# Attention front inside the loop: evictions by VectorE, items every second step, group 0's key copies issued by ScalarE

## Chip, core and metric

One NeuronCore of a Trainium2 chip runs the whole program. The metric is device time in microseconds, the median of several runs. A profile of one execution gives each instruction's start and duration and the clock granted to TensorE.

## What is computed

A macaron block over 2048 tokens of width 128, in float32: half a mixture-of-experts feed-forward, attention, half a feed-forward. Only the attention matters here (8 heads of 16 dimensions, one sequence):

```python
xn = (x - mu) * rsqrt(var + 1e-05) * ln_g + ln_b      # of an already normalised x
q, k, v = (heads of xn @ W.T for W in (Wq, Wk, Wv)); q, k = rope(q), rope(k)
attn = softmax(where(causal, q @ k.T / sqrt(d), -inf));   out = attn @ v
qp, kp = q[..., :3] @ head_dirs, k[..., :3] @ head_dirs
geo_attn = softmax(where(causal, qp[:, None] * kp[None, :], -inf))
out = out + head_scales * (geo_attn @ v - out)
x = x + out @ Wo.T
```

## The kernel before

The program runs a first feed-forward, then `attention`, then a second feed-forward. The attention is hand-scheduled: each engine has its own list of instructions, run in order, and semaphores link them.

**The loop.** `STEPS` has 160 steps, in the order of four query groups c of 512 tokens, then four pairs of heads, then the key tiles j (4(c + 1) of 128 keys). A pair and a group are a unit: 16 units of 4, 8, 12 or 16 steps. In a step TensorE multiplies the main scores (L910, with the causal mask L914) and the geometric ones (L931, mask L926) of two heads into one PSUM tensor; ScalarE takes two exponentials (L1124); TensorE multiplies the probabilities with the values (L989). TensorE is one step ahead with scores: in step s it does main scores of s + 1, the first item, values of s - 1, geometric scores of s + 1, then the other items of step s. Scores of a step wait for the exponentials of the step before.

**Items** are pieces of other work that share two PSUM banks in turn (`max_ps`): item n needs the bank that item n - 2 has left. Most are score maxima, needed ahead of each unit's softmax: a product (L949) that VectorE reduces (L1323, or L1329 on the diagonal). After a unit's last one, VectorE forms the negative maxima in three bfloat16 parts, TensorE turns them (`turn`, L952), VectorE copies them out, and SyncE stores them into `qt` (`store_shift`).

**The front** of group g makes queries, keys and values of 512 tokens out of further items: `x` (transposes of the normalised rows, L962), `q`, `k` (L965), `v` (L968), `dots` (products with the head directions, L972) and four `select` (L976), which lay the dots out for the geometric scores. Between them: VectorE applies the rope (`rope`, three operations), POOL adds (`add`), and query and key are split into three bfloat16 parts by ScalarE (`first_part`, `second_part`) and POOL (`first_rest`, `last_part`). VectorE takes the running maximum over the keys' dots (`largest`), ScalarE and POOL split the dots in three. SyncE copies the parts into `qt` and `kt`, six DMAs each (`lay`). `FRONT_BEGINS` gives the step from which a group's front counts, `front_items` the steps of its products, and `front(g, at)` ScalarE's work in the step `begins + at`. Group 0 and part of group 1 are made ahead of the loop (`BEGIN_ITEMS`). Who evicts an item is said by `by_scalar`: before, ScalarE takes x, v, dots and the query selections, VectorE the rest.

Of the kernel before, what the change touches and what calls it, by code (L numbers as in the profile page):

```python
# [754 lines left out]
FRONT_BEGINS = {1: -5, 2: 18, 3: 54}  # L755


def front_items(g):

    at = {1: ("x", g), 2: ("q", g), 3: ("k", g), 4: ("v", g), 5: ("dots", g)}  # L760
    for half in range(HALVES):
        for m in range(2):
            at[9 + 2 * half + m] = ("select", g, m, half)
    return at
# [6 lines left out]
def all_items():  # L771

    begin = [("x", 0), ("q", 0), ("k", 0), ("v", 0), ("x", 1), ("dots", 0), ("q", 1), ("k", 1), ("v", 1)] + selects(0) + plan([0, 1])
    steps = spread(plan(list(range(2, len(UNITS)))))
    for g, begins in FRONT_BEGINS.items():
        for at, item in front_items(g).items():
            if begins + at >= 0:
                steps[begins + at] = steps[begins + at] + [item]
    return begin, steps
# [9 lines left out]
def by_scalar(item):  # L789

    return item[0] in ("x", "v", "dots") or item[0] == "select" and item[2] == 0
# [7 lines left out]
def attend(k):  # L799
# [4 lines left out]
    with ExitStack() as ctx:  # L804
# [89 lines left out]
        def _(pe):  # L894
# [104 lines left out]
            for n in range(len(BEGIN_ITEMS)):  # L999
                run_item(n)  # L1000
            main_scores(0)
            geo_scores(0)
            for st in range(len(STEPS)):
# [17 lines left out]
        def _(act):  # L1021
# [56 lines left out]

            def front(g, at):
                if at == 1:  # L1080
                    columns_out(g)
                if at == 4:
                    v_out(g)
                    first_part(g, 0)
                if at == 5:
                    first_part(g, 1)
                    dots_out(g)
                if at == 6:
                    second_part(g, 0)
                if at == 7:  # L1090
                    second_part(g, 1)
                    dot_first(g)
                if at == 8:
                    dot_second(g)
                if at in (9, 11):
                    queries_out(g, (at - 9) // 2)
# [7 lines left out]
            first_part(0, 0)  # L1104
            first_part(0, 1)
            columns_out(1)
            second_part(0, 0)
            second_part(0, 1)
            dots_out(0)
            roots(2, slice(2 * GB, NT))  # L1110
            dot_first(0)
# [4 lines left out]
            first_part(1, 0)  # L1116
            s.activation(one[:], k.c("lane", 0, 1), ACT.Exp)
# [72 lines left out]
        def _(sp):  # L1190
# [5 lines left out]
            def lay(g):  # L1196

                for m, to in enumerate((k.qt, k.kt)):
                    sp.wait_ge(part2, 2 * g + m + 1)
                    for j, product in enumerate(PRODUCTS):  # L1200
                        sp.dma_start(to[j * D:(j + 1) * D, :, of_group(g)], parts[m][:, product[m]]).then_inc(laid[g], 16)
# [17 lines left out]
            for u in range(2, len(UNITS)):  # L1219
                for g in range(2, NG):  # L1220
                    begins = FRONT_BEGINS[g]
                    if g + 1 < NG and STEP_OF.get(("turn", u - 1), -1) < begins + 4 <= STEP_OF["turn", u]:
                        load_tables(g + 1)
                    if STEP_OF.get(("turn", u - 1), -1) < begins + 9 <= STEP_OF["turn", u]:
                        lay(g)
# [3 lines left out]
        def _(dve):  # L1229
# [81 lines left out]
            def run_item(n):  # L1311
# [27 lines left out]
                elif kind in ("q", "k"):  # L1339
                    rope(item[1], kind == "k", m)  # L1340
                else:
                    _, g, _, half = item
                    v.tensor_scalar(k.gk[:, half, of_group(g)], m, k.c("ones_rows"), None, ALU.add).then_inc(out_by_vector, 1)
# [30 lines left out]
            run_item(NUMBER["k", 0])  # L1374
            moments(2)
            moments(3)
            first_rest(0)
            first_rest(1)
# [9 lines left out]
            for st in range(len(STEPS)):  # L1388
# [9 lines left out]
                for g, at in fronts(st):  # L1398
                    if at == 6:
                        largest(g)  # L1400
# [131 lines left out]
```

## Time and profile before

| | |
|---|---|
| median of 3 runs | 717.03 us (716.77 to 717.62) |
| profiled execution: time, span | 713.51 us, 711.7 us |
| TensorE busy | 566.7 us, 80% |
| VectorE busy | 386.2 us, 54% |
| ScalarE busy | 385.0 us, 54% |
| POOL busy | 146.9 us, 21% |
| mean granted clock of TensorE | 0.854 |

Times of the trace are microseconds from the span's start. The granted clock is 1.00 at 2.4 GHz and 0.50 at 1.2 GHz; a value between is a mean over both. A busy TensorE is not one at its peak, since matmul ends are modelled, so the loop is read by its steps, two exponentials each, and by who waits for whom. The first exponential starts at 147.05 and the last at about 601.

### The profile page before, as it was taken

To read this page: it belongs to the slowest core of one execution; us is meant where nothing else is said; L and a number is where in the kernel's file an instruction comes from. 1 tells how busy PE (TensorE), PEld (TensorE's weight loads), DVE (VectorE), ACT (ScalarE), POOL (GpSimd) and SP (SyncE) were. 2 spreads that over 40 slices of the span, in tenths; PEclk is the share of its full clock that TensorE was granted. 3 is DMA by queue.
4 is the path that set the end of the run, shared out by engine and by line. 5 is a ranking of instruction groups with operands and counts; after the bars stand their busy time and mean duration, and the time that the engine had idled before them with its cause. 6 is when DMAs were issued, how large, how long until landed. Compare 5 with 4: busy or idle time off the path is not lost. (4 is left out here: it accounts for less than half of the span.)

```text
span 711.7 us, 10668 instructions
## 1 busy us (share of the span) xinstructions
PE 566.7 (80%) x3635; PEld 255.6 (36%) x3635; DVE 386.2 (54%) x1121; ACT 385.0 (54%) x636; POOL 146.9 (21%) x150
## 2 busy tenths in 40 slices
PE   3269916577888786999888899999999998544993
PEld 3269912122332221233322232332323221544993
DVE  4646648626685353576554566666566310644662
ACT  2146614234454153467636678778787887312662
POOL 1067735215000241000024000000000000004775
PEclk9999966555998666699977999999999999755998
DMA  9622133607000170000001500000000000421220
GB/s 277 156 43 55 41 107 65 84 1 90 2 1 0 31 87 3 0 1 2 1 1 28 62 2 1 1 1 2 1 1 1 2 1 0 118 61 32 52 50 19
DMA packets 30970, 26.41 MB, mean 37 GB/s; under 512 B 4390, under 2 KB 27343, under 8 KB 30915
## 3 DMA queue, kind: packets, MB, share of 16 engines
q1 hardware_dynamic: 27974, 20.52, 14.5%
q0 software_dynamic: 2944, 5.22, 3.4%
q8 instruction: 30, 0.49, 0.3%
q14 instruction: 22, 0.18, 0.1%
HBM read 15.07 MB, written 5.18 MB: 28 GB/s over the span
## 5 line engine op out<-in xcount | busy, mean ns | idle before, releaser
L1124 ACT ACTIVATE prob_a<-score_ps 128x1024 f32<-128x1024 f32 (+3 forms) x320 | 273.6, 895 | 103.2 <-PE score_ps L931 66.4
L1323 DVE TENSOR_REDUCE part_max<-max_ps 128x1 f32<-128x512 f32 x192 | 130.4, 689 | 97.8 <-PE max_ps L949 95.9
L989 PE MATMUL acc_ps<-prob_a,va 128*32 128x512 f32 (+3 forms) x1280 | 163.1, 583 | 0.1
L949 PE MATMUL max_ps<-kt,qt 96*128 96x512 bf16 (+2 forms) x320 | 118.5, 389 | 15.4 <-DVE part_max L1329 5.7
L910 PE MATMUL score_ps<-qt,kt 99*128 99x512 bf16 (+3 forms) x320 | 92.9, 374 | 24.7 <-ACT prob_a L1124 24.3
L1329 DVE CUSTOM_DVE_ANT_0 masked<-max_ps,cb 128x128 f32<-128x128 f32 (+3 forms) x128 | 61.3, 486 | 63.4 <-PE max_ps L949 63.1
L527 POOL DMA_INDIRECT rows_second<-rows_dram_second,gather_index_second x23 | 22.4, 975 | 262.4 <-DVE gather_index_second L481 255.7
L931 PE MATMUL score_ps<-gq,gk 15*128 15x512 bf16 (+3 forms) x320 | 60.3, 373 | 0.2 <-ACT prob_a L1124 0.2
L949 PEld LDWEIGHTS max_ps<-kt,qt 96*128 96x128 bf16 x320 | 29.9, 100 | 64.7 <-issue 29.5
L910 PEld LDWEIGHTS score_ps<-qt,kt 99*128 99x128 bf16 x320 | 28.4, 102 | 56.9 <-ACT prob_a L1124 36.1
L931 PEld LDWEIGHTS score_ps<-gq,gk 15*128 15x128 bf16 x320 | 15.2, 92 | 89.1 <-ACT prob_a L1124 59.0
L989 PEld LDWEIGHTS acc_ps<-prob_a,va 128*32 128x32 f32 x1280 | 26.2, 112 | 54.4 <-issue 39.4
L1150 POOL TENSOR_TENSOR roped<-roped,rest 128x512 f32<-128x512 f32 x8 | 10.5, 1314 | 168.1 <-DVE rest L1307 168.1
L564 ACT ACTIVATE hT_second<-banks_second,w_of_second 128x128 f32<-128x128 f32 x92 | 26.3, 369 | 14.0 <-PE banks_second L588 13.9
L564 ACT ACTIVATE hT_first<-banks_first,w_of_first 128x128 f32<-128x128 f32 x92 | 26.3, 369 | 13.7 <-PE banks_first L588 13.6
L1348 DVE COPY acc_rows<-acc_ps 128x512 f32<-128x512 f32 x16 | 11.0, 688 | 37.0 <-PE acc_ps L989 36.9
L527 POOL DMA_INDIRECT rows_first<-rows_dram_first,gather_index_first x23 | 22.5, 976 | 41.8 <-DVE gather_index_first L481 35.0
L588 PE MATMUL banks_second<-xn_col_second,w_of_second 128*128 128x128 f32 x184 | 26.4, 290 | 0.0
L588 PE MATMUL banks_first<-xn_col_first,w_of_first 128*128 128x128 f32 x184 | 26.1, 287 | 0.0
L597 PE MATMUL banks_second<-w_second,hT_second 128*128 x184 | 25.1, 281 | 0.7 <-ACT hT_second L564 0.7
L597 PE MATMUL banks_first<-w_first,hT_first 128*128 x184 | 24.5, 276 | 0.6 <-ACT hT_first L564 0.6
L539 POOL DMA_INDIRECT out_x<-y_second,scatter_index_second x23 | 23.3, 1012 | 7.0 <-issue 5.8
(244 smaller groups left out, 665.3 us busy)
## 6 DMA issues: line engine op xcount, KB each, us to landing
qt<-parts SPq DMA_DIRECT2D x24, 128.0 KB, 4.4
kt<-parts SPq DMA_DIRECT2D x24, 128.0 KB, 6.9
w<-in_W SPq DMA_DIRECT2D x8, 256.0 KB
w_first<-in_W SPq DMA_DIRECT2D x8, 256.0 KB, 5.1
rope_tables<-in_constants SPq DMA_DIRECT2D x4, 512.0 KB, 4.1
w_second<-in_W SPq DMA_DIRECT2D x8, 256.0 KB, 4.5
rows_dram_first<-x_rows SPq DMA_DIRECT2D x1, 1056.0 KB, 6.0
rows_dram_second<-x_rows SPq DMA_DIRECT2D x1, 1056.0 KB, 5.9
```

What stands on the lines that cost most here:

```text
L527: nc.gpsimd.indirect_dma_start(rows[:, b, :], None, rows_dram, at).then_inc(gathered[b % LANES], 16)
L539: nc.gpsimd.indirect_dma_start(x_dram, at, y[:, b, :], None, bounds_check=T - 1, oob_is_err=False).then_inc(y_stored, 16)
L564: last = nc.scalar.activation(hT[n][:, f, :], hid_ps[n][:, f, :], ACT.Silu, bias=w1[b % W1_AHEAD][:, F + f:F + f + 1])
L588: last = nc.tensor.matmul(hid_ps[n][:, f, :], w1[b % W1_AHEAD][:, f * P:(f + 1) * P], xnT[n][:], start=True, stop=True)
L597: last = nc.tensor.matmul(y_ps[n][:, 0:C], hT[n][:, f, :], w2[:, bass.ds(e * F + f * P, P)], start=(f == 0), stop=(f == KF - 1))
L910: last = nc.tensor.matmul(score_ps[:, MAIN, hd, off:], k.kt[:, pair * 2 + hd, j * P:(j + 1) * P], k.qt[:, pair * 2 + hd, q], start=True, s ...
L931: last = nc.tensor.matmul(score_ps[:, GEO, hd, off:], k.gk[own, h // 4, j * P:(j + 1) * P], k.gq[own, h // 4, q], start=not diagonal(st), ...
L949: last = nc.tensor.matmul(m[:, 0:width], k.qt[0:KQ, h, q0:q0 + P], k.kt[0:KQ, h, w * CH:w * CH + width], start=True, stop=True)
L989: last = nc.tensor.matmul(acc_ps[UNIT_OF[st] % 2][o:o + 32, off:], k.va[:, j, pair * 2 + hd, :], prob[st % SLOTS][:, kind, hd, off:], star ...
L1124: s.activation(prob[st % SLOTS][:, kind, :, off:], score_ps[:, kind, :, off:], ACT.Exp).then_inc(exp_done, 1)
L1323: v.tensor_reduce(row[:, DIAGONAL - c + w:DIAGONAL - c + w + 1], m, AX.X, ALU.max).then_inc(out_by_vector, 1)
L1329: v.tensor_tensor_reduce(masked[turn % 2][:, 0:width], m[:, 0:width], k.future(width), 1.0, -3e38, ALU.add, ALU.max, row[:, DIAGONAL:DIAGO ...
```

## The change

1. `by_scalar`: in groups 2 and 3 VectorE evicts x, v and dots, and query selections in all groups but the first. VectorE's `run_item` gets these evictions, and ScalarE's `front` loses them.
2. `front_items`: the five products come every second step (0, 2, 4, 6, 8), the selections at 14, 16, 18, 20. `FRONT_BEGINS` moves so that each group is ready for its first unit as before: the products of group 2 stand in steps 17 to 25 and 31 to 37 (they stood in 19 to 23 and 27 to 30), those of group 3 in steps 50 to 58 and 64 to 70 (55 to 59 and 63 to 66). Group 1's selections stand in steps 5, 7, 9 and 11.
3. ScalarE's casts in the loop follow: first parts at 4 and 6, second parts at 6 and 8, dots at 10 and 11. VectorE's running maximum comes at 9.
4. Ahead of the loop: group 1's dots product and its casts move out of the first steps, unit 0's turn comes right behind unit 0's maxima, and unit 1's turn behind the scores of step 0. ScalarE takes the first and second parts of group 0 in another order and issues the six copies of group 0's keys; SyncE keeps the queries.

```diff
-FRONT_BEGINS = {1: -5, 2: 18, 3: 54}
+FRONT_BEGINS = {1: -9, 2: 17, 3: 50}
...
-    at = {1: ("x", g), 2: ("q", g), 3: ("k", g), 4: ("v", g), 5: ("dots", g)}
-    for half in range(HALVES):
-        for m in range(2):
-            at[9 + 2 * half + m] = ("select", g, m, half)
+    at = {0: ("x", g), 2: ("q", g), 4: ("k", g), 6: ("v", g), 8: ("dots", g)}
+    for n, item in enumerate(selects(g)):
+        at[14 + 2 * n] = item
     return at
...
-    begin = [("x", 0), ("q", 0), ("k", 0), ("v", 0), ("x", 1), ("dots", 0), ("q", 1), ("k", 1), ("v", 1)] + selects(0) + plan([0, 1])
+    begin = [("x", 0), ("q", 0), ("k", 0), ("v", 0), ("x", 1), ("dots", 0), ("q", 1), ("k", 1), ("v", 1)] + selects(0)
+    begin += unit_items(0) + [("turn", 0), ("dots", 1)] + unit_items(1) + [("turn", 1)]
...
-    return item[0] in ("x", "v", "dots") or item[0] == "select" and item[2] == 0
+    return item[0] in ("x", "v", "dots") and item[1] < 2 or item[0] == "select" and item[1] == 0 and item[2] == 0
...
-            for n in range(len(BEGIN_ITEMS)):
+            for n in range(len(BEGIN_ITEMS) - 1):
                 run_item(n)
             main_scores(0)
             geo_scores(0)
+            run_item(len(BEGIN_ITEMS) - 1)
...
+            def lay_keys():
+
+                act.wait_ge(part2, 2)
+                for j, (_, b) in enumerate(PRODUCTS):
+                    s.dma_start(k.kt[j * D:(j + 1) * D, :, of_group(0)], parts[1][:, b]).then_inc(laid[0], 16)
+
             def front(g, at):
-                if at == 1:
-                    columns_out(g)
-                if at == 4:
-                    v_out(g)
-                    first_part(g, 0)
-                if at == 5:
-                    first_part(g, 1)
-                    dots_out(g)
-                if at == 6:
-                    second_part(g, 0)
-                if at == 7:
-                    second_part(g, 1)
+                if g > 1:
+                    if at in (4, 6):
+                        first_part(g, (at - 4) // 2)
+                    if at in (6, 8):
+                        second_part(g, (at - 6) // 2)
+                if at == 10:
                     dot_first(g)
-                if at == 8:
+                if at == 11:
                     dot_second(g)
-                if at in (9, 11):
-                    queries_out(g, (at - 9) // 2)
...
-                for m, to in enumerate((k.qt, k.kt)):
+                for m, to in enumerate((k.qt, k.kt) if g else (k.qt,)):
...
-                    if STEP_OF.get(("turn", u - 1), -1) < begins + 9 <= STEP_OF["turn", u]:
+                    if STEP_OF.get(("turn", u - 1), -1) < begins + 10 <= STEP_OF["turn", u]:
...
+                elif kind == "x":
+                    wait_ready(dve, ("v", item[1] - 1))
+                    v.tensor_scalar(xnT[:], m, k.gain[:], k.shift_in[:], ALU.mult, ALU.add).then_inc(out_by_vector, 1)
+                elif kind == "v":
+                    out = k.va[:, item[1] * GB:(item[1] + 1) * GB, :, 0:D].rearrange("p i h d -> p (i h) d")
+                    v.tensor_copy(out, m.rearrange("p (n d) -> p n d", d=D)).then_inc(out_by_vector, 1)
+                elif kind == "dots":
+                    dve.wait_ge(dot_part2, item[1])
+                    v.tensor_copy(dots[0:DOT_ROWS], m[0:DOT_ROWS]).then_inc(out_by_vector, 1)
...
-                    if at == 6:
+                    if at == 9:
                         largest(g)
```

The order that follows, on ScalarE where the front of group 2 is made. `prob_a` are the exponentials, `xnT_a` and `va` the evictions of x and v, `parts` the casts of query and key, `dots` the eviction of the dots. Before:

```order
L1124 ACTIVATE prob_a<-score_ps 128x2x384 x2
L1042 ACTIVATE xnT_a<-max_ps,ln_shift,gain 128x512
L1124 ACTIVATE prob_a<-score_ps 128x1024 x2
L1124 ACTIVATE prob_a<-score_ps 128x2x256 x2
L1124 ACTIVATE prob_a<-score_ps 128x1024 x2
L1047 COPY va<-max_ps 128x32x16
L1053 CAST parts<-roped 128x512
L1124 ACTIVATE prob_a<-score_ps 128x2x128 x2
L1053 CAST parts<-roped 128x512
L1063 COPY dots<-max_ps 48x512
```

The same place now (line numbers of the changed kernel, four higher for the exponentials and one higher for the casts):

```order
L1128 ACTIVATE prob_a<-score_ps 128x2x256 x2
L1054 CAST parts<-roped 128x512
L1128 ACTIVATE prob_a<-score_ps 128x1024 x2
L1128 ACTIVATE prob_a<-score_ps 128x2x128 x2
L1054 CAST parts<-roped 128x512
L1058 CAST parts<-rest 128x512
L1128 ACTIVATE prob_a<-score_ps 128x1024 x4
L1058 CAST parts<-rest 128x512
```

The three evictions out of `max_ps` are gone from between the exponentials, and the casts stand two steps apart, with one first part directly ahead of a second part.

On TensorE ahead of the loop, behind the maxima of unit 0 (L949 are maxima, L952 a turn, L972 the dots of group 1):

```order
 L952 MATMUL max_ps<-cb,shift_parts 24x128
-L949 MATMUL max_ps<-kt,qt 128x128
-L949 MATMUL max_ps<-kt,qt 128x256
-L949 MATMUL max_ps<-kt,qt 128x384
-L949 MATMUL max_ps<-kt,qt 128x512
+L972 MATMUL max_ps<-roped,dirs_of 48x512 x2
+L949 MATMUL max_ps<-kt,qt 128x128
+L949 MATMUL max_ps<-kt,qt 128x256
+L949 MATMUL max_ps<-kt,qt 128x384
+L949 MATMUL max_ps<-kt,qt 128x512
```

The dots product, which stood in step 0, is now between unit 0's turn and all eight maxima of unit 1, four of which stood ahead of that turn.

## Rows read from the trace of the kernel before

**Rows 1.** Windows, exponentials L1124 alone: us, ScalarE busy (count), granted clock, DMA share, GB/s
```profile
147.04:209.93 62.89, 23.98 (x34) 0.74 0.22 26
209.93:309.23 99.30, 35.56 (x42) 0.71 0.16 22
335.46:408.46 73.00, 36.01 (x43) 0.86 0.19 23
185.89:207.33 21.44, 11.27 (x16) 1.00 0.01 1
207.33:215.15 7.82, 6.07 (x6) 1.00 0.01 2
408.46:464.12 55.66, 43.82 (x51) 1.00 0.01 1
```

**Rows 2.** Waits of ScalarE, 210 to 309.2: us in total, times, longest us
```profile
ACT gq L1077 <- PE max_ps L976: 12.1, 2, 6.5
ACT dots L1063 <- PE max_ps L972: 7.8, 1, 7.8
...
ACT va L1047 <- PE max_ps L968: 7.0, 1, 7.0
ACT xnT_a L1042 <- PE max_ps L962: 3.5, 1, 3.5
ACT dot_parts L1069 <- DVE dots L1285: 3.1, 1, 3.1
```

**Rows 3.** Windows: PE, PEld, DVE, ACT, POOL busy (count), granted clock, DMA share, GB/s
```profile
218.00:222.00 4.00, 2.67 (x18) 0.86 (x16) 2.92 (x10) 0.92 (x2) 0.00 (x0) 1.00 0.00 0
222.00:226.00 4.00, 3.17 (x19) 0.89 (x19) 0.62 (x3) 2.77 (x4) 0.00 (x0) 0.72 0.00 0
226.00:230.00 4.00, 3.54 (x10) 1.10 (x13) 2.30 (x5) 0.42 (x1) 0.00 (x0) 0.50 0.00 0
230.00:234.00 4.00, 3.42 (x18) 0.89 (x14) 3.35 (x11) 1.63 (x2) 1.26 (x1) 0.93 0.00 0
```

**Rows 4.** Timeline (start, us, instruction), dots products at full and at half clock
```profile
114.52 1.91 PE L972 MATMUL max_ps<-roped,dirs_of 24*48 24x512 f32 x4
...
151.31 3.64 PE L972 MATMUL max_ps<-roped,dirs_of 24*48 24x512 f32 x4
```

**Rows 5.** Groups by line and form, 147 to 410: count, busy us, mean ns, idle before
```profile
L972 PE MATMUL max_ps<-roped,dirs_of 24*48 24x512 f32 x12 | 10.9, 1063 | 0.5 <-DVE part_max L1323 0.5
...
L965 PE MATMUL max_ps<-xnT_a,wqk 128*128 128x512 f32 x8 | 6.2, 872 | 1.4 <-DVE part_max L1323 0.8 <-DVE part_max L1329 0.6
...
L976 PE MATMUL max_ps<-dot_parts,cb 96*128 96x512 bf16 x12 | 5.5, 460 | 3.4 <-DVE part_max L1323 2.4 <-DVE part_max L1329 0.8
...
L1343 DVE TENSOR_SCALAR gk<-max_ps,cf 128x512 bf16<-128x512 f32 x6 | 4.5, 746 | 0.8 <-PE max_ps L976 0.6
L1284 DVE TENSOR_TENSOR_SCAN kd_upto<-dots,kd_carry 16x512 f32<-16x512 f32 x3 | 4.5, 1485 | 0.1
...
L1285 DVE SCALAR_TENSOR_TENSOR dots<-dots,kd_upto 16x512 f32<-16x512 f32 x3 | 2.8, 941 | 0.1
```

**Rows 6.** Timeline: copies of group 2, and first maxima that need keys
```profile
134.20 0.48 PE L949 MATMUL max_ps<-kt,qt 96*128 96x128 bf16 x2 [2.61 <-DMA kt<-parts]
...
253.81 3.88 SPq L1201 DMA_DIRECT2D qt<-parts  x6
257.74 3.85 SPq L1201 DMA_DIRECT2D kt<-parts  x6
...
268.81 0.59 PE L949 MATMUL max_ps<-kt,qt 96*128 96x512 bf16 x2 [1.59 <-DMA kt<-parts]
```

**Rows 7.** Timeline ahead of the loop: a copy, the last selection's eviction, a turn
```profile
126.42 0.59 ACT L1047 COPY va<-max_ps 128x512 f32<-128x512 f32 x1 [3.52 <-PE max_ps L968]
...
131.63 0.75 DVE L1343 TENSOR_SCALAR gk<-max_ps,cf 128x512 bf16<-128x512 f32 x1 [0.70 <-PE max_ps L976]
...
145.55 0.27 PE L952 MATMUL max_ps<-cb,shift_parts 128*24 128x128 bf16 x1 [1.91 <-DVE shift_parts L1295]
```

More of the change, by code:

```diff
@@ L1104, in _ @@
             first_part(0, 0)
+            second_part(0, 0)
             first_part(0, 1)
             columns_out(1)
-            second_part(0, 0)
             second_part(0, 1)
@@ L1110, in _ @@
             roots(2, slice(2 * GB, NT))
+            lay_keys()
             dot_first(0)
@@ L1116, in _ @@
             first_part(1, 0)
+            first_part(1, 1)
+            second_part(1, 0)
+            dots_out(1)
+            second_part(1, 1)
             s.activation(one[:], k.c("lane", 0, 1), ACT.Exp)
@@ L1221, in _ @@
                     begins = FRONT_BEGINS[g]
-                    if g + 1 < NG and STEP_OF.get(("turn", u - 1), -1) < begins + 4 <= STEP_OF["turn", u]:
+                    if g + 1 < NG and STEP_OF.get(("turn", u - 1), -1) < begins + 5 <= STEP_OF["turn", u]:
                         load_tables(g + 1)
-                    if STEP_OF.get(("turn", u - 1), -1) < begins + 9 <= STEP_OF["turn", u]:
+                    if STEP_OF.get(("turn", u - 1), -1) < begins + 10 <= STEP_OF["turn", u]:
                         lay(g)
@@ L1340, in run_item @@
                     rope(item[1], kind == "k", m)
-                else:
-                    _, g, _, half = item
-                    v.tensor_scalar(k.gk[:, half, of_group(g)], m, k.c("ones_rows"), None, ALU.add).then_inc(out_by_vector, 1)
+                elif kind == "x":
[7 more added lines that the diff above has]
+                    v.tensor_copy(dots[0:DOT_ROWS], m[0:DOT_ROWS]).then_inc(out_by_vector, 1)
+                elif item[2]:
+                    v.tensor_scalar(k.gk[:, item[3], of_group(item[1])], m, k.c("ones_rows"), None, ALU.add).then_inc(out_by_vector, 1)
+                else:
+                    v.tensor_copy(k.gq[:, item[3], of_group(item[1])], m).then_inc(out_by_vector, 1)
             def acc_to_rows(u):
@@ L1374, in _ @@
             run_item(NUMBER["k", 0])
+            first_rest(0)
             moments(2)
+            first_rest(1)
             moments(3)
-            first_rest(0)
-            first_rest(1)
             variances(slice(2 * GB, NT))
```

## The prediction

> **What bounds the kernel now.** I first read the page's clock row and its slices, then cut the attention loop into stretches, then read who waits for whom in them. The loop has 160 steps, and two exponentials on ScalarE (L1124) belong to each, so their count gives the steps of a stretch. [rows 1] shows three quiet stretches at a granted clock of 1.00, the 2.4 GHz level: steps 8 to 15 (16 exponentials in 21.44 us, 2.68 us a step), steps 16 to 18 (6 in 7.82, 2.61), steps 71 to 95 (50 and a cut one in 55.66, 2.23). The three stretches in which a group's front (layernorm columns to keys) is made are slower: steps 0 to 16 take 62.89 us at a mean clock of 0.74, steps 17 to 37 take 99.30 at 0.71, steps 50 to 70 take 73.00 at 0.86. At the quiet rates 17, 21 and 21 steps would be 45.6, 54.8 and 46.8 us. The excess is 17.3 + 44.5 + 26.2 = 88 us, and that is all that this change can act on in the loop.
>
> [rows 2] says who makes it in the middle stretch: ScalarE, which runs in order, stood 12.1, 7.8, 7.0, 3.5 and 3.1 us before the front's copies, 33.5 in all, and the exponentials of the next step stood behind each copy. A copy at the end of step s needs a product that TensorE makes only after it has finished the scores of step s + 1; the next scores then need the exponential that ScalarE is holding back. The second part of the excess is the clock. [rows 3]: TensorE was busy 2.67 of 4 us, and the granted clock went from 1.00 through 0.72 to 0.50 and back to 0.93 within some 10 us. A mean of 0.74 over 62.89 us is 2 x 0.26 x 62.89 = 33 us at 1.2 GHz; likewise 58 us and 20 us in the other two. What that costs stands in [rows 4]: the four dots products took 1.91 us at the full clock and 3.64 at the half one, so a busy TensorE loses about half of the low time: up to 55 of the 88 us. Waits and clock overlap, so the two are not added.
>
> **The change, part by part.** *Evictions move to VectorE.* For groups 2 and 3 the copies of x, v, dots and query selections leave ScalarE, for group 1 the query selections. ScalarE keeps only casts whose inputs come from POOL and VectorE. The waits of [rows 2] before L1042, L1047, L1063 and L1077 (30.4 of 33.5) have no instruction left that could make them. VectorE gets five evictions a group at 0.75 us [rows 5], 3.7 us, in stretches of 60 us and more. They are cheap as work. What costs is order: a rope (three operations, the same before and after) and the running maximum (1.49 + 0.94 us, [rows 5]) stand ahead of score maxima, and TensorE has only two banks for items. That existed before, under the low clock; now it can show. I take 1.2, 3.3 and 2 us for the three stretches, between 0 (covered by TensorE's scores and values) and 5 each (twice the running maximum).
>
> *Every second step.* The chain x, q, k, v, dots gets 8 steps instead of 4, and the selections 6 instead of 3, so a POOL addition or subtraction has two steps before TensorE wants it. The products themselves stay: dots, q and k, and selections are 10.9/3 + 6.2/2 + 5.5/3 = 8.6 us a group in [rows 5], at mixed clocks; scaled by 1.91 over 10.9/3 they are 4.5, and I put them at 6 with v and x's transposes. The quiet rates hold none of it, so I add 6 to each of the later two stretches and 1 to the first, which keeps only selections (bounds 0, hidden in TensorE's gaps, and 10).
>
> *Waits that stay.* ScalarE's first dots cast still follows the running maximum by one step (it was 6 and 7, it is 9 and 10), so its 3.1 us of [rows 2] stays. At step begins + 6 a second cast now follows the first directly and needs a POOL subtraction; I give it 1.4 (bounds 0 and 3.1). Together 4.5 us in group 2, and 3 in group 3, where VectorE is less loaded.
>
> *The keys of group 2.* The maxima of the first unit of group 2 still begin in step 27, and they need all 12 copies. In the trace their first issue was at 253.81, the keys' at 257.74, and TensorE started at 268.81 after 1.59 us of waiting [rows 6]: 11.1 us from the keys' issue. Now the keys' last part is ready at the end of step 25, two steps of about 3.6 us before the product that wants it. 11.1 less 7.2 leaves 3.9; I take 3, since the queries' copies go earlier than before, with 0 and 6 as bounds. Group 3 has twelve steps of room and waits for nothing.
>
> *Ahead of the loop.* ScalarE issues group 0's key copies, behind a square root and ahead of a cast. SyncE needed 3.85 us for six [rows 6]; ScalarE stood idle 3.52 us before L1047 shortly after [rows 7], and the selections wait for that copy's chain, so I cost the issue at 0 (without that cover 3.9). TensorE waited 2.61 us for these keys, until 134.20 [rows 6]. The last selection's eviction ended at 131.63 + 0.75 [rows 7], the next bound, so at most 1.8 us come back. By the Trainium skill (DMA: Bandwidth & Descriptors, section "Issuing engines are not separate DMA queues") copies issued from two engines share the same DMA engines and save only time of issue. By that rule the gain would be nearer 0, and the sum 1.8 us longer; the trace leans that way, since all twelve copies were issued in 7.8 us but landed after 15.0. Group 1's dots products now stand ahead of unit 1's maxima: 3.64 us at the half clock [rows 4]. Against it, turn 1 moves behind the first step's scores, and TensorE had stood 1.91 us for it [rows 7]. 3.6 - 1.8 - 1.9 is 0; bounds -3 and +4. In return ScalarE's copy of these dots and three casts leave steps 0 to 3. SyncE's queue keeps its order but for group 3, whose copies go ahead of one more store of the shifts, long before it is due.
>
> **Sum.** Low clock in the first stretch: 33 us now; a recovery as in [rows 3] would be 7. The loop still begins at the half clock, so I take 20, the middle, which costs 10. In the second I take two falls, 12 us, cost 6; in the third one, 6 us, cost 3.
> - Steps 0 to 16: 45.6 + 1 + 1.2 + 10 = 57.8, from 62.9: -5.1.
> - Steps 17 to 37: 54.8 + 6 + 3.3 + 4.5 + 3 + 6 = 77.6, from 99.3: -21.7.
> - Steps 50 to 70: 46.8 + 6 + 2 + 3 + 3 = 60.8, from 73.0: -12.2.
> - Ahead of the loop: 0.
>
> That is -39 us: the profiled execution's 713.5 becomes 674.5. It lies 3.5 below the median of the runs shown, 717.0, so the median becomes 678.
>
> **The rivals.** *The front hides wholly.* The waits left fall away (4.5 + 3), so do the keys' (3), VectorE's order (6.5) and the falls of the later stretches (9): another -26, 652. For it: ScalarE keeps few instructions of a front, and every one has two steps for its input but one. Against it: that one, the dots cast, and with it each group still has a running maximum that ScalarE waits for.
>
> *The clock keeps dropping.* Shorter waits remain, but each still brings the clock down: low time 30 us in the first stretch, 40 in the second, 20 in the third. That is 52 us more than I assumed, at a half: +26, 704. [rows 3] speaks for it: 4 us with TensorE busy 2.67 were enough to bring the clock to 0.50 soon after. Against it: steps 8 to 18 kept 1.00 [rows 1], with the same short waits for banks as any other step. [...]
>
> *TensorE stays at 1.2 GHz through the fronts: slower.* If VectorE becomes the bound of each front step, TensorE idles a little in all of them, and the three stretches of 17, 21 and 21 steps, now spread over more steps, run wholly low. Their low time would be some 57.8 + 77.6 + 60.8 = 196 us in length where I assumed 38; were 160 low, that is 122 more, at a half +61: 739. The point from which it decides: my gain of 39 is used up when the low time passes 38 + 78 = 116 us; before it was 111. Against it: VectorE's added 3.7 us a group is a twentieth of such a stretch.
>
> *The evictions don't do what they say:* if ScalarE's waits only change their name, to casts that wait on POOL, the stretches keep the excess, and the time stays within a few us of 717. For it there is only the second cast at begins + 6.
>
> **How the numbers follow.** 55% for the forecast's band (660 to 692), 16% for the hidden front, 19% for the dropping clock, 6% for slower, 4% for no change to speak of, split between a little faster and within 0.2% (1.4 us, about what a measurement of this kernel can tell from no change). The range takes in the first three: 652 to 704. Faster 0.92, same 0.02, slower 0.06.
>
> **What would show it.** In the profile after: no ScalarE wait for front products in the loop beyond the running maximum's; 21 steps of group 2 in 70 to 85 us and of group 3 in 57 to 65; a mean clock above 0.85 in the first and 0.95 in the later two; TensorE waiting about 3 us for group 2's keys; the first exponential within 4 us of 147. It is wrong if the clock of steps 17 to 37 stays near 0.7, if VectorE is busy over 85% there, or if the wait for keys in step 27 passes 6 us.

## The result and the profile after

| | before | after |
|---|---|---|
| median | 716.9 us (716.2 to 717.62) | **677.42 us** (671.11 to 681.25) |
| ratio | | 0.942, interval 0.9334 to 0.9506 |
| profiled execution: time, span | 713.51, 711.7 us | 680.72, 678.9 us |
| TensorE, VectorE, ScalarE busy | 566.7, 386.2, 385.0 us | 551.8, 395.0, 380.0 us |
| mean granted clock | 0.854 | 0.880 |

The median is 39.5 us lower, where 39 were predicted. Some executions fall into a slower state (of after's four, the one of 681.25 us): ratios here and below leave these out, medians and ranges hold all runs. The two profiled executions are only 32.8 us apart: this one of after lies 3.3 us above its median, the one of before 3.4 below. The loop is read by its steps again, two exponentials each (L1128 now). Windows of after at the starts of steps 0, 17, 38, 50 and 71, exponentials alone; columns are length, ScalarE busy (count), granted clock, DMA share, GB/s:

```profile
148.11:203.48 55.37, 24.04 (x34) 0.82 0.25 30
203.48:287.38 83.90, 36.12 (x42) 0.80 0.17 26
287.38:318.49 31.11, 19.86 (x24) 0.83 0.00 1
318.49:375.37 56.88, 36.32 (x43) 1.00 0.24 29
375.38:566.82 191.44, 156.42 (x176) 1.00 0.01 1
```

Against [rows 1] the three fronts take 7.5, 15.4 and 16.1 us less, the steps 38 to 49, which hold no front, 4.9 more (they took 26.22), the quiet rest 0.4 more, and the loop begins 1.07 us later. The first line is where the loop begins at the half clock; the third is the surprise, a low clock in steps that the change doesn't touch.

**ScalarE's waits.** Those of after in steps 17 to 37, then in steps 50 to 70 (total, times, longest); rows that wait for scores are left out:

```profile
ACT parts L1054 <- POOL roped L1154: 2.9, 2, 1.7
ACT dot_parts L1070 <- DVE dots L1289: 2.9, 1, 2.9
ACT parts L1058 <- POOL rest L1158: 0.5, 1, 0.5
```

```profile
ACT dot_parts L1070 <- DVE dots L1289: 2.1, 1, 2.1
ACT parts L1054 <- POOL roped L1154: 1.0, 2, 0.5
ACT parts L1058 <- POOL rest L1158: 0.5, 1, 0.5
```

The four waits for front products that headed [rows 2] are gone, 30.4 us of them. What is left is 6.3 and 3.6 us, for the running maximum and for POOL.

**TensorE's clock.** Windows of after around steps 23 to 29 (PE, PEld, DVE, ACT, POOL busy with counts, granted clock, DMA share, GB/s), to be read beside [rows 3]:

```profile
222.00:226.00 4.00, 2.91 (x22) 1.22 (x23) 3.65 (x12) 0.77 (x2) 0.48 (x1) 1.00 0.01 2
226.00:230.00 4.00, 3.92 (x16) 0.54 (x14) 1.39 (x5) 2.69 (x4) 4.00 (x4) 0.55 0.48 137
...
254.00:258.00 4.00, 0.86 (x6) 0.51 (x6) 3.83 (x10) 2.25 (x4) 2.52 (x4) 0.89 0.00 0
258.00:262.00 4.00, 4.00 (x18) 0.87 (x17) 1.42 (x5) 0.60 (x1) 4.00 (x6) 0.50 0.00 0
```

Twice a stretch in which VectorE is full (3.65 and 3.83 of 4 us) and TensorE is not (2.91 and 0.86) stands ahead of a fall to 0.50. The engine that TensorE waits for there has changed: it was ScalarE, it is VectorE. That these stretches make the falls is not shown by their standing ahead of them; the last section comes back to it. In the loop the clock was low to 154.7, then from 164.9 to 178.6, 226.4 to 250.3, 257.1 to 263.9 and 284.4 to 298.0; in steps 50 to 70, where 6 us were assumed, it never fell.

**VectorE's order in steps 26 to 28.** Timelines of after (start, us, instruction, idle time before it), TensorE, then VectorE, then POOL:

```profile
252.38 0.39 PE L949 MATMUL max_ps<-kt,qt 96*128 96x512 bf16 x1
255.26 0.39 PE L949 MATMUL max_ps<-kt,qt 96*128 96x512 bf16 x1 [2.49 <-DVE part_max L1333]
...
257.86 0.29 PE L949 MATMUL max_ps<-kt,qt 96*128 96x128 bf16 x1 [1.87 <-DVE part_max L1327]
```

```profile
250.59 1.27 DVE L1288 TENSOR_TENSOR_SCAN kd_upto<-dots,kd_carry 16x512 f32<-16x512 f32 x1
251.89 0.68 DVE L1289 SCALAR_TENSOR_TENSOR dots<-dots,kd_upto 16x512 f32<-16x512 f32 x1
...
253.44 1.15 DVE L1376 TENSOR_TENSOR mixed<-scaled 128x128 f32<-128x128 f32 x1
...
255.85 1.15 DVE L1298 CAST shift_parts<-shift 128x8 bf16<-128x8 f32 x1
```

```profile
253.30 1.15 POOL L1167 TENSOR_TENSOR dots<-dots,dot_parts 32x512 f32<-32x512 f32 x1 [14.95 <-ACT dot_parts L1070]
255.82 1.15 POOL L1172 TENSOR_TENSOR dot_parts<-dots,dot_parts 32x512 bf16<-32x512 f32 x1 [1.38 <-ACT dot_parts L1074]
```

The running maximum (1.27 + 0.68), the mix of a finished unit and the end of another stand together ahead of a score maximum, and TensorE stops for 2.49 and 1.87 us. Two of VectorE's operations take 1.15 us there that take 0.29 and 0.17 elsewhere; more on that at the end.

**The keys.** SyncE's queue in after, and TensorE in step 5:

```profile
152.02 3.84 SPq L1205 DMA_DIRECT2D qt<-parts  x6
155.90 3.84 SPq L1205 DMA_DIRECT2D kt<-parts  x6
```

```profile
163.43 0.39 PE L949 MATMUL max_ps<-kt,qt 96*128 96x512 bf16 x1
167.05 0.58 PE L949 MATMUL max_ps<-kt,qt 96*128 96x512 bf16 x1 [3.23 <-DMA kt<-parts]
```

A wait of 3.23 us for keys is there, but for those of group 1, not of group 2. The maxima of group 2's first unit began at 252.38 (shown above) without any wait for keys, where [rows 6] has 1.59.

**Ahead of the loop.** ScalarE's queue, then TensorE in after, beside [rows 6, 7]:

```profile
120.43 3.93 ACTq L1084 DMA_DIRECT2D kt<-parts  x6
124.40 0.62 ACT L1070 CAST dot_parts<-dots 32x512 bf16<-32x512 f32 x1 [3.76 <-issue]
126.56 0.58 ACT L1048 COPY va<-max_ps 128x512 f32<-128x512 f32 x1 [1.54 <-PE max_ps L968]
```

```profile
132.80 0.48 PE L949 MATMUL max_ps<-kt,qt 96*128 96x128 bf16 x2 [0.85 <-DMA kt<-parts]
...
138.65 0.27 PE L952 MATMUL max_ps<-cb,shift_parts 128*24 128x128 bf16 x1 [1.90 <-DVE shift_parts L1299]
138.85 3.65 PE L972 MATMUL max_ps<-roped,dirs_of 24*48 24x512 f32 x4
```

ScalarE's six issues took 3.93 us and held its first dots cast to 124.40, but the copy behind it began at 126.56, where it was 126.42: the wait before that copy shrank from 3.52 to 1.54 us, so the issue cost nothing there. Unit 0's maxima start 1.40 us earlier, at 132.80. The wait of 1.91 us before turn 1 [rows 7] has gone and come back as 1.90 us before turn 0, since the dots product now stands behind that turn.

### The profile page after: what moved, and what is told of

Same layout as the page of the kernel before. It is cut to its first block and busy times, and to the rows that moved or that the text cites. A ratio compares the mean times of both kernels' runs of the same rounds, so it can differ in the third digit from the quotient of the medians.

```text
span 678.9 us, 10667 instructions
## 1 busy us (share of the span) xinstructions
PE 551.8 (81%) x3635; PEld 254.2 (37%) x3635; DVE 395.0 (58%) x1133; ACT 380.0 (56%) x624; POOL 145.9 (21%) x150
## 5 line engine op out<-in xcount | busy, mean ns | idle before, releaser
L1128 ACT ACTIVATE prob_a<-score_ps 128x1024 f32<-128x1024 f32 (+3 forms) x320 | 274.7, 894 | 127.6 <-PE score_ps L931 72.6
L989 PE MATMUL acc_ps<-prob_a,va 128*32 128x512 f32 (+3 forms) x1280 | 159.3, 571 | 0.1
L949 PE MATMUL max_ps<-kt,qt 96*128 96x512 bf16 (+2 forms) x320 | 115.9, 380 | 18.5 <-DVE part_max L1333 6.5
L910 PE MATMUL score_ps<-qt,kt 99*128 99x512 bf16 (+3 forms) x320 | 90.3, 365 | 5.3 <-ACT prob_a L1128 4.8
L949 PEld LDWEIGHTS max_ps<-kt,qt 96*128 96x128 bf16 x320 | 29.4, 99 | 69.6 <-issue 27.7
L989 PEld LDWEIGHTS acc_ps<-prob_a,va 128*32 128x32 f32 x1280 | 26.0, 111 | 51.0 <-issue 39.5
L910 PEld LDWEIGHTS score_ps<-qt,kt 99*128 99x128 bf16 x320 | 29.2, 101 | 30.4 <-ACT prob_a L1128 12.6
L564 ACT ACTIVATE hT_first<-banks_first,w_of_first 128x128 f32<-128x128 f32 x92 | 26.3, 368 | 13.5 <-PE banks_first L588 13.3
L564 ACT ACTIVATE hT_second<-banks_second,w_of_second 128x128 f32<-128x128 f32 x92 | 26.3, 368 | 13.5 <-PE banks_second L588 13.3
```

What stands on the lines that cost most here:

```text
L564: last = nc.scalar.activation(hT[n][:, f, :], hid_ps[n][:, f, :], ACT.Silu, bias=w1[b % W1_AHEAD][:, F + f:F + f + 1])
L910: last = nc.tensor.matmul(score_ps[:, MAIN, hd, off:], k.kt[:, pair * 2 + hd, j * P:(j + 1) * P], k.qt[:, pair * 2 + hd, q], start=True, s ...
L949: last = nc.tensor.matmul(m[:, 0:width], k.qt[0:KQ, h, q0:q0 + P], k.kt[0:KQ, h, w * CH:w * CH + width], start=True, stop=True)
L989: last = nc.tensor.matmul(acc_ps[UNIT_OF[st] % 2][o:o + 32, off:], k.va[:, j, pair * 2 + hd, :], prob[st % SLOTS][:, kind, hd, off:], star ...
L1128: s.activation(prob[st % SLOTS][:, kind, :, off:], score_ps[:, kind, :, off:], ACT.Exp).then_inc(exp_done, 1)
```

## The experiments

Ten kernels, each timed beside the kernel before (its median 717.62 us beside the first four of the table, 719.3 beside the next four, 717.89 beside the last two). For each, the length of the stretches (steps) in its profiled run, and in brackets the us in it at the half clock, summed from the granted clock:

| kernel | median us (range) | ratio | 0–16 | 17–37 | 38–49 | 50–70 |
|---|---|---|---|---|---|---|
| before | 716.9 (716.2–717.62) | 1 | 62.9 (32) | 99.3 (58) | 26.2 (0) | 73.0 (21) |
| after | 677.42 (671.11–681.25) | 0.942 | 55.4 (20) | 83.9 (34) | 31.1 (11) | 56.9 (0) |
| evict_only | 686.49 (678.92–694.77) | 0.9524 | 67.0 (46) | 78.6 (24) | 26.2 (0) | 65.8 (24) |
| scalar_evicts | 706.37 (705.3–706.72) | 0.9872 | 57.6 (26) | 95.2 (42) | 28.0 (3) | 67.7 (8) |
| keys_by_sync | 676.48 (671.66–681.72) | 0.9431 | 55.4 (20) | 83.9 (34) | 31.1 (11) | 56.7 (0) |
| group1_first | 668.77 (663.09–675.48) | 0.9345 | 48.3 (8) | 75.9 (17) | 26.7 (0) | 58.0 (3) |
| group2_earlier | 668.36 (664.61–672.4) | 0.9342 | 52.6 (23) | 78.8 (17) | 26.4 (0) | 58.3 (7) |
| dots_later | **661.78** (656.19–664.12) | 0.9238 | 52.9 (23) | 73.4 (10) | 26.7 (0) | 55.1 (0) |
| both | 668.63 (666.43–672.88) | 0.9376 | 49.4 (10) | 81.3 (21) | 26.4 (0) | 55.1 (0) |
| after_again | 670.04 (668.37–676.95) | 0.9395 | 54.4 (18) | 75.7 (13) | 34.3 (18) | 58.0 (3) |
| turn_covered | 669.12 (666.92–672.62) | 0.9409 | 54.2 (18) | 75.8 (13) | 31.1 (11) | 56.9 (0) |
| covered_best | 661.6 (658.57–671.16) | 0.9286 | 52.7 (23) | 76.2 (17) | 26.7 (0) | 55.1 (0) |

**Evictions alone (evict_only).** The kernel before, with only the evictions moved (VectorE's `run_item` as in the change):

```diff
-    return item[0] in ("x", "v", "dots") or item[0] == "select" and item[2] == 0
+    return item[0] in ("x", "v", "dots") and item[1] < 2 or item[0] == "select" and item[1] == 0 and item[2] == 0
...
-                if at == 1:
-                    columns_out(g)
                 if at == 4:
-                    v_out(g)
                     first_part(g, 0)
                 if at == 5:
                     first_part(g, 1)
-                    dots_out(g)
+                    if g < 2:
+                        dots_out(g)
...
-                if at in (9, 11):
-                    queries_out(g, (at - 9) // 2)
```

> The kernel before with one part of the change alone: VectorE evicts x, v and dots of groups 2 and 3 and the query selections of groups 1 to 3, in the old steps, one product a step. Theory (ScalarE's in-order copies held the exponentials back): the waits of 7.8, 7.0, 12.1 and 3.5 us before the copies go, and most of the gain is here: 690 to 700 us, steps 17 to 37 in 85 to 92 us. Rival (the chain x, q, k, v, dots is too tight at one product a step, whoever evicts): the waits move to TensorE and VectorE, and the time stays above 708.

It came to 686.49 us, below the 690 to 700 expected: 31 of the changed kernel's 40. The waits for the moved copies are gone; of the four only the one before the copy of group 1's dots is left, which stays on ScalarE (5.5 us). Steps 17 to 37 took 78.6 us, between the two profiles of after (83.9, and 75.7 in after_again).

**Everything but that (scalar_evicts).** The changed kernel, with the evictions on ScalarE again:

```diff
-    return item[0] in ("x", "v", "dots") and item[1] < 2 or item[0] == "select" and item[1] == 0 and item[2] == 0
+    return item[0] in ("x", "v", "dots") or item[0] == "select" and item[2] == 0
...
+                    if at == 0:
+                        columns_out(g)
+                    if at == 6:
+                        v_out(g)
...
+                    if at == 8:
+                        dots_out(g)
...
+                if at in (14, 18):
+                    queries_out(g, (at - 14) // 4)
```

> The changed kernel with its evictions given back to ScalarE: products still every second step, same begin, same key copies by ScalarE, but ScalarE copies x, v, dots and the query selections again, each behind the exponentials of the product's step. Theory (in-order copies are the cause): every such copy still waits for a product that comes after the next step's scores, so ScalarE waits 20 us or more in all for them in steps 17 to 37, the clock of that stretch stays at 0.75 or below, and the time is 695 to 712. Rival (the spacing is what counts): within 8 us of the changed kernel's 677.

706.37 us, so spacing and start alone bring 11. The clock of steps 17 to 37 was 0.78, a little above the 0.75 expected. ScalarE's waits of this kernel in steps 17 to 37:

```profile
ACT dots L1064 <- PE max_ps L972: 8.3, 1, 8.3
ACT gq L1078 <- PE max_ps L976: 7.3, 2, 3.8
...
ACT va L1048 <- PE max_ps L968: 5.3, 1, 5.3
ACT xnT_a L1043 <- PE max_ps L962: 3.3, 1, 3.3
```

The list of [rows 2] is back, 24.2 us, though the items stand two steps apart. So it is not their distance but the copy's place among the exponentials that makes ScalarE wait. By the ratios, 4.8 per cent for the evictions and 1.3 for the rest stand against 5.8 for the whole (6.0 in after_again): the two parts add within the spread.

**Who issues the keys (keys_by_sync).** The changed kernel, SyncE issues group 0's keys as before:

```diff
-            lay_keys()
...
-                for m, to in enumerate((k.qt, k.kt) if g else (k.qt,)):
+                for m, to in enumerate((k.qt, k.kt)):
```

> The changed kernel with group 0's key copies back on SyncE, behind the six of the queries. Theory (the transfers set the end, not their issue, and the selections end at about 132 in any case): TensorE starts unit 0's maxima 0 to 1 us later than the changed kernel's 132.80, and the time is that of the changed kernel within its spread, 671 to 681. Rival (a second issuing engine brings the keys earlier): TensorE starts at 134 or later, and what the changed kernel gained there, 1.4 us, is lost.

676.48 us, the same. TensorE began unit 0's maxima 0.16 us later, once the offset of 0.80 us of this trace is taken off (133.76 against 132.80; its first selection already stands at 130.07, against 129.27). So the 1.40 us at 132.80 come from the other order of the splitting: in both kernels SyncE begins the queries' copies about 2 us earlier than before (117.18 in after, 117.99 here with the offset, 119.14 before). This is what the rule of the Trainium skill that the prediction weighed (DMA: Bandwidth & Descriptors, section "Issuing engines are not separate DMA queues") would have, and the trace agrees: 0.16 us for a second issuing engine.

**Turn 0 uncovered (turn_covered).** The changed kernel, with one item moved:

```diff
-    begin += unit_items(0) + [("turn", 0), ("dots", 1)] + unit_items(1) + [("turn", 1)]
+    begin += unit_items(0) + [("dots", 1), ("turn", 0)] + unit_items(1) + [("turn", 1)]
```

> The changed kernel with one item moved ahead of the loop: group 1's dots product stands between unit 0's maxima and unit 0's turn, not behind the turn. Theory (the start came out 1.07 us late since unit 0's end on VectorE, from the last maximum to the shift's parts, lost its cover and TensorE stood 1.90 us before turn 0): that wait goes, the dots product of 3.65 us covers it, and the stretch from unit 0's first maximum (132.80) to the first exponential (148.12), 15.3 us, becomes 13.4. Rival (VectorE's reductions of unit 1 pace what follows, and the wait only moves behind the turn): 15 us or more. The loop is the same in both, so the median stays within the spread of the changed kernel, 663 to 680.

TensorE in this kernel:

```profile
133.30 0.48 PE L949 MATMUL max_ps<-kt,qt 96*128 96x128 bf16 x2 [0.99 <-DMA kt<-parts]
...
137.19 3.65 PE L972 MATMUL max_ps<-roped,dirs_of 24*48 24x512 f32 x4
140.76 0.28 PE L952 MATMUL max_ps<-cb,shift_parts 128*24 128x128 bf16 x1
```

No wait is left before the turn, and the first exponential comes at 146.59: 13.3 us behind unit 0's first maximum, where it was 15.3. The missed 1.07 us of the start was this uncovered end of unit 0.

**Group 1's copies first (group1_first).** The changed kernel, one line of SyncE's queue moved:

```diff
             store_shift(0)
-            store_shift(1)
             lay(1)
+            store_shift(1)
```

> The changed kernel with SyncE's copies of group 1 ahead of the store of unit 1's shifts instead of behind it. In the profile of the changed kernel TensorE waits 3.23 us in step 5 for group 1's keys, issued from 155.90 on, and the clock falls at 164.9 and comes back at 178.6. Theory (that wait made the fall): keys are issued by about 149, the wait is gone, the low clock after step 4 is gone or under 4 us, and the time falls by 3 + 13.7 / 2 = 10 us, to 664 to 670. Rival (the fall comes from VectorE's order in those steps, the wait only hides it): the wait goes but the clock still falls between steps 4 and 9, and the gain is 0 to 3 us. Against both: the store of unit 1's shifts now stands behind twelve copies, and step 4's scores could wait for it.

The keys' issue went from 155.90 to 146.85, the wait of 3.23 us and the fall from 164.9 to 178.6 are gone, and steps 0 to 16 took 48.3 us (7.1 less). Behind unit 1's shifts the copies had stood for nothing that they needed. group2_earlier, dots_later, both and covered_best keep this line; their steps 0 to 16 took 49.4 to 52.9 us, as the loop's first low clock lasts longer in most of them, against 54.2 to 55.4 in the four profiles with after's order. The median alone, 668.77 us, does not show the gain: after itself came to 677.42 and, timed again, to 670.04.

**Group 2 a step earlier (group2_earlier).** On top of group1_first:

```diff
-FRONT_BEGINS = {1: -9, 2: 17, 3: 50}
+FRONT_BEGINS = {1: -9, 2: 16, 3: 50}
```

> The kernel with group 1's copies first, and group 2's front one step earlier (begins at 16). In that kernel's profile TensorE idles in steps 27 and 28 (1.40 and 1.87 us), while VectorE goes through the running maximum (2.1 us), the mix of a unit (about 2 us), a diagonal maximum and the five operations that end the next unit, all in a row; the clock is low from 232.2 to 239.0 and from 242.4 to 252.6. Now the running maximum comes at step 25 and the mix stays at 27, and the rope of the keys no longer meets the end of unit 6. Theory (VectorE's order makes these falls): both idles shrink under 0.8 us, low clock in steps 17 to 37 falls from 17 to under 8 us, and the time by 3 to 6 us. Rival (the falls come from ScalarE's wait for the running maximum, 2.89 us, which stays): low clock stays at 14 or more, and the time within 2 us.

A miss: 668.36 us, no change, with 17 us at the half clock in steps 17 to 37 as in group1_first. These are the numbers that the rival had, but they don't decide for it: the two idles of steps 26 to 28 are gone, and TensorE, then VectorE, then POOL of this kernel show two new ones:

```profile
215.50 0.61 PE L949 MATMUL max_ps<-kt,qt 96*128 96x512 bf16 x1 [2.39 <-DVE part_max L1327]
...
230.37 0.50 PE L949 MATMUL max_ps<-kt,qt 96*128 96x512 bf16 x2 [2.30 <-DVE part_max L1327]
```

```profile
213.00 1.05 DVE L1371 TENSOR_TENSOR inv<-inv,share 128x16 f32<-128x16 f32 x1
...
227.48 1.12 DVE L1298 CAST shift_parts<-shift 128x8 bf16<-128x8 f32 x1
228.63 1.07 DVE L1299 TENSOR_TENSOR shift_parts<-shift,shift_parts 128x8 bf16<-128x8 f32 x1
```

```profile
212.76 1.26 POOL L1154 TENSOR_TENSOR roped<-roped,rest 128x512 f32<-128x512 f32 x1 [47.41 <-DVE rest L1311]
...
227.42 1.16 POOL L1158 TENSOR_TENSOR rest<-roped,parts 128x512 f32<-128x512 f32 x1 [0.38 <-ACT parts L1054]
228.53 1.15 POOL L1162 TENSOR_TENSOR parts<-rest,parts 128x512 bf16<-128x512 f32 x1
```

The collision moved from the running maximum to the ropes: now a rope and a unit's end or mix fall together.

**Dots casts a step later (dots_later), and both.** On top of group1_first; `both` has this edit and group2_earlier's:

```diff
-                if at == 10:
-                    dot_first(g)
                 if at == 11:
+                    dot_first(g)
+                if at == 12:
                     dot_second(g)
```

> The kernel with group 1's copies first, and ScalarE's two casts of the dots one step later in each group (11 and 12 instead of 10 and 11), so that the running maximum is done when ScalarE asks for it. Theory of the run before (VectorE's order): ScalarE's waits of 3.45, 2.89 and 2.09 us go, TensorE's idles in steps 27 and 28 stay over 1 us, and the time falls by 0 to 3 us. Rival (ScalarE's wait for the running maximum holds the exponentials and makes the falls): low clock in steps 17 to 37 goes from 17 to under 8 us, the one in group 3's steps (3.4) goes, and the time falls by 5 or more.

> Both edits on top of group 1's copies first: group 2 one step earlier, the casts of the dots one step later. If they act on different waits the gains add: 4 to 8 us below the kernel with group 1's copies first alone, 660 to 665; if on the same one, the better of the two alone.

dots_later is the fastest, 661.78 us, with every run below those of the three other kernels timed beside it; against group1_first, timed elsewhere, the intervals of the ratios overlap (0.914 to 0.9335, and 0.9229 to 0.9461). ScalarE waits no more for the running maximum, and steps 50 to 70 lose 1.7 us against after at the same full clock (56.88 and 55.14), so that wait of 2.1 us cost most of its length. In steps 17 to 37 neither reading came out whole: 10 us stayed at the half clock, where the rival had under 8 and group1_first 17, and TensorE's idles shrank to 0.59 and 1.48 us (1.40 and 1.87 in group1_first), where the theory had over 1. The casts' POOL work had moved away from VectorE's operations too (last section), so the edit does not tell ScalarE's wait from VectorE's order. Both together: 668.63, so the gains don't add, and the earlier group 2 costs 6.9 us here. TensorE stood 2.14 and 3.01 us for VectorE at 216.06 and 227.18 in it, the two places of group2_earlier.

**The same kernel again (after_again).**

> The changed kernel as it is, beside the three others on the same chip. Its four runs so far went from 671 to 681 us with mean clocks of 0.880 to 0.888. Theory (the falls of the clock, and where they begin, carry the spread): the same median within 4 us, and in any other run the quiet steps 71 to 158 take 191 us again, while the three front stretches differ by their low time over two. Rival (the spread is the chip's): the quiet steps differ as much.

The median, 670.04 us, lies 7.4 below the first, where 4 were allowed. Its windows by the same steps (columns as in the first view):

```profile
148.61:202.98 54.37, 24.15 (x34) 0.83 0.25 30
202.98:278.67 75.69, 36.14 (x42) 0.91 0.21 29
278.67:312.95 34.28, 20.09 (x24) 0.74 0.00 1
```

The same program took 8.2 us less in steps 17 to 37 and 3.2 more in 38 to 49 than in the first profile, with 13 and 18 us at the half clock instead of 34 and 11. Steps 71 to 158 were 191.4 us both times. So what differs between these two profiles of one program is where and how long the clock is low, and the first had a long fall (keys_by_sync has the same). In the second, the maxima of group 2's first unit did wait for keys:

```profile
244.73 0.38 PE L949 MATMUL max_ps<-kt,qt 96*128 96x512 bf16 x1 [0.88 <-DMA kt<-parts]
```

Pairs at equal work also price the clock: (83.90 - 75.69) / (33.7 - 13.0) = 0.40 us per us at the half clock in steps 17 to 37, (31.11 - 26.68) / 10.7 = 0.41 in 38 to 49 (against group1_first), (52.57 - 48.31) / (22.5 - 7.9) = 0.29 in 0 to 16 (group2_earlier against group1_first, the same program up to step 15).

**Both gains (covered_best).** turn_covered's line in dots_later:

> The same item moved in the fastest version so far (group 1's copies ahead of unit 1's shifts, dots casts a step later, 661.78 us). Theory: 1.9 us less ahead of the loop, and 660 in the median, within the spread. Rival: the first steps' low clock, which reached to 157 or to 172 us in the runs so far, decides more than the wait does: 655 to 668 with the first 17 steps anywhere from 48 to 53 us.

661.6 us, no faster than 661.78. The loop began at 146.20, 1.9 us earlier than in dots_later, as the theory has it; steps 17 to 37 took 2.9 more, with 17 us at the half clock against 10. What the start gave is smaller than what the clock moves from run to run.

## Why the prediction came out near, step by step

| | predicted | measured (profiled pair) | after_again |
|---|---|---|---|
| ahead of the loop | 0 | +1.1 | +1.6 |
| steps 0 to 16 | -5.1 | -7.5 | -8.5 |
| steps 17 to 37 | -21.7 | -15.4 | -23.6 |
| steps 38 to 49 | 0 | +4.9 | +8.1 |
| steps 50 to 70 | -12.2 | -16.1 | -15.0 |
| sum | -39.0 | -33.0 | -37.4 |

**Right: the main mechanism.** ScalarE's in-order copies between exponentials made the waits; taken away they bring 31 us alone. With them went much of the low clock of steps 17 to 37 (24 us in evict_only, 58 before), though not that of the other fronts. That the front's eviction work on VectorE is cheap as work held too: VectorE is busy 395.0 us, 8.8 more than before, over the whole program. The rival that the evictions don't do what they say fell with evict_only, and the one of a whole run of fronts at 1.2 GHz with after's 65 us of low clock in the loop, of the 116 from which it would have decided. The front that hides wholly is out by the 6.3 and 3.6 us of ScalarE's waits that stayed.

**Wrong place: the keys.** "I take 3" for group 2's keys in step 27 was 0, and 0.88 in after_again. A wait of that size came in step 5 for group 1's keys, whose copies the prediction didn't follow past unit 1's shifts: it took SyncE's queue as unchanged but for group 3. Yet turn 1 had moved behind the first step, and so had its shifts, and the copies stood behind them. group1_first showed it.

**Mis-sized: the low clock.** The step "in the second I take two falls, 12 us, cost 6" was 34 us here and 13 in after_again, so its size differs from run to run of one program; the third stretch's 6 were 0 and 3. A fall that ran on into steps 38 to 49 was not in the sum at all, and both profiles have it (+4.9 and +8.1). Of the prediction's own signs, the clock failed in this profile: 0.82 and 0.80 in the first two stretches, where above 0.85 and above 0.95 stood. The price, "a busy TensorE loses about half of the low time", was too high: 0.29 to 0.41 by the pairs above; that part of TensorE's slower work lies in gaps that the step has anyway would explain it, but is not shown. In steps 0 to 16 the length was right (20) but cost 0.29 x 20 = 6, not 10; with the 3.2 of the keys that is 9, and the step still came out 2.4 shorter than the sum. In steps 17 to 37 the clock cost 0.40 x 33.7 = 13 where 6 stood: without any low time the stretch would be 83.9 - 13.5 = 70.4, against 77.6 - 6 = 71.6 in the sum.

The rival in which the clock keeps dropping was half right for this stretch in this profile (34 us of its 40), and not in after_again (13). The clock fell within the stop of 3.23 us and soon behind that of 2.49, and in group1_first, without the first of these, its fall is gone. The Trainium skill (TensorE: Matmul & The Clock Gate, section "HAM oscillation — how this bites in real kernels") tells of a matmul loop in which the wait for a DMA in each tile leaves the next tile at the low clock; the trace agrees at the 3.23 us for keys. But the fall at 226.4 has no stop over 0.82 us just ahead, and not every longer stop makes one. What spoke for the rival, 4 us with TensorE busy 2.67, has its like in the trace of before itself (columns as in [rows 3]):

```profile
388.00:392.00 4.00, 2.68 (x17) 0.60 (x15) 2.65 (x8) 1.66 (x3) 3.14 (x4) 1.00 0.90 140
```

Stops of 1.60 us ended at 392.28 and 399.12, and the clock stayed at 1.00 from 384.2 to the end of the loop.

**Sizes near.** ScalarE's remaining waits: 6.3 and 3.6 us for 4.5 and 3. VectorE's order: 2.49 + 1.87 us of idle TensorE at steps 26 to 28 for the 3.3 (1.46 + 1.88 in after_again), and just where it had been put, at the running maximum. **Missed: the start.** "3.6 - 1.8 - 1.9 is 0" took 1.9 as gone with turn 1; it moved to turn 0, and the keys gave 1.4 of the 1.8, by the order of the splitting and not by the second issuing engine.

The sum's errors are +1.1, -2.4, +6.3, +4.9 and -3.9, which is 6.0 too low for the profiled execution; 674.5 was forecast for it and 680.72 came. That the median is within 0.6 us of the forecast is then partly luck: it was lifted by 3.5 us for the distance of before's profile from its median, while after's profile lay 3.3 on the other side. And the same program, timed again, had a median of 670.04 us, 8 below the forecast.

## What to carry to other kernels

A copy on an in-order engine that also makes what the copy's producer waits for costs far more than its own time; move it to an engine that the producer doesn't wait for, before spacing the work out. When a block of work is moved, follow every queue that holds its successors: two of the steps that went wrong here are a store that slid ahead of some key copies, and a wait that slid from one turn to the other. Where an engine has become the one that is waited for, moving work in time moves a collision and may make a new one, so look at what it lands beside.

## What the hardware showed that was not expected

**VectorE stretched while POOL ran.** In after the mix (L1376, 128x128) took 0.29 us in fifteen of sixteen places and 1.15 in the one at 253.44, the cast L1298 (128x8) 0.17 and once 1.15, at 255.85. Each began behind a POOL operation that had begun 0.03 to 0.14 us before (253.30 and 255.82 above), and each ended within 0.15 us of POOL's end. In group2_earlier it is 1.05, 1.12 and 1.07 us for three operations of otherwise 0.17, each beside POOL again. In dots_later POOL's operation comes at another time: there L1298 takes 0.17 in all fifteen places, and the cast ahead of it, L1296, 0.75 instead of 0.17, again to POOL's end. Reductions that read PSUM show none: the two at 257.12, with POOL running, took 1.28 us together, 0.68 each. The Trainium skill (SBUF — State Buffer, section "SBUF: two separate sides") tells of a pair of ports that VectorE and GpSimd lock against each other for a whole instruction, and the loser waits; the trace agrees in that the stretch lasts to POOL's end. Not every such operation is hit so: the cast L1296 ran from 164.80 with POOL busy all along and took 0.28. POOL ran tensor-scalar operations there; beside those alone no operation of a mix or a unit's end in these traces took over 0.22 us more than usual, while each that took 0.7 us or more stood beside a tensor-tensor one of POOL. (1.15 - 0.29) + (1.15 - 0.17) = 1.8 us of the 4.4 that TensorE stood in steps 26 to 28 are such stretches. The second one reaches TensorE in full: with 0.98 us of stretch in the unit's end its stop was 1.87 us (after, group1_first), with 0.58 it was 1.48 (dots_later), with 0.33 it was 1.22 (covered_best).

**The clock rises at different times in the same code.** In steps 0 to 16 group1_first and dots_later differ only by ScalarE's two dots casts of group 1, one step later. Windows of group1_first, then of dots_later:

```profile
158.00:168.00 10.00, 8.46 (x77) 3.56 (x74) 8.56 (x35) 5.58 (x9) 7.61 (x10) 1.00 0.00 1
```

```profile
158.00:171.00 13.00, 12.79 (x70) 3.96 (x62) 7.10 (x31) 5.33 (x8) 7.42 (x10) 0.50 0.00 0
```

One is at 2.4 GHz from about 157 on, the other at 1.2 GHz until 171.5 with TensorE busy 12.79 of 13 us. The casts don't decide it: group2_earlier, which is group1_first's program up to step 15, rose at 170.6, and both, which is dots_later's, at 155.6. What decides stays open; no run here settles it.

**The same stop comes with a fall and without.** TensorE in step 36, in after and then in group1_first, the same instructions around it in both:

```profile
283.66 0.39 PE L949 MATMUL max_ps<-kt,qt 96*128 96x512 bf16 x1 [0.90 <-DVE part_max L1327]
```

```profile
270.85 0.39 PE L949 MATMUL max_ps<-kt,qt 96*128 96x512 bf16 x1 [0.91 <-DVE part_max L1327]
```

In after the clock fell at 284.4 and stayed low until 298.0, which is the fall of steps 38 to 49; in group1_first it stayed at 1.00. The four profiles with after's order of SyncE's copies and VectorE's evictions all have that fall (11 to 18 us in steps 38 to 49), the five with group1_first's line have none. So a stop alone does not tell whether the clock falls; what else it takes is not shown.
